# Two-layer cross-attention on one core: order of the first head of layer 2, and ACT's order in every head

### What is the reference?

```python
# layer 1
q, k, v = LN(x) @ Wq.T + bq, LN(c) @ Wk.T + bk, LN(c) @ Wv.T + bv
x = x + (softmax(q @ k.T) @ v) @ Wd.T + bd
# layer 2, 8 heads of 256
Q, K, V = heads(x @ Wq), heads(c @ Wk), heads(c @ Wv)
score = where(mask, Q @ K.T / sqrt(256), -inf)
out = concat_heads(softmax(score) @ V) @ Wo + x
return LN(out) * gamma + beta
```

### Which lines change?

In the first head of layer 2 the two weight pieces (A2, B1) go through the ring ahead of the values of batch 1 (V10, V11), whose loads, rounding and splitting are spread over later steps. PE does both absorbs of A at step 3 and the queries at step 4, and waits for the values only in head 1. ACT, DVE and POOL get orders to match; DVE adds the layer-1 output of batch 1 ahead of the block transpose of step 2. In all heads ACT rounds the step's PE product and does the exponential ahead of rounding the block fetched for two steps before, the weights of A are rounded and split at step 0 instead of 1, POOL splits weights ahead of the fetched block, and DVE moves `minimum` and `split_folded` forward. The absorb of A makes 192 columns instead of 256 in layer 2; the last 64 were a copy.

```diff
-(PC_A0, PC_B0, PC_A1, PC_KA0, PC_KR0, PC_V00, PC_V01, PC_KA1, PC_KR1, PC_V10, PC_V11) = range(11)
+(PC_A0, PC_B0, PC_A1, PC_KA0, PC_KR0, PC_V00, PC_V01, PC_KA1, PC_KR1, PC_A2, PC_B1, PC_V10, PC_V11) = range(13)
...
-         PC_KA1: 10, PC_KR1: 11, PC_V10: 13, PC_V11: 15}
+         PC_KA1: 10, PC_KR1: 11, PC_A2: 12, PC_B1: 13, PC_V10: 15, PC_V11: 17}
...
-    return 2 * h + (PC_V11 + 2)
+    return PC_A2 + 1 if isinstance(h, int) and h == 0 else 2 * h + PC_V11
...
+    if isinstance(h, int) and h == 0:
+        return PC_B1 + 1
...
-        return 2 * h + (PC_V11 + 2)
-    return 2 * h + (PC_V11 + 3)
+        return 2 * h + PC_V11
+    return 2 * h + (PC_V11 + 1)
...
-                sp.wait_ge(piece_split, 2 * h + PC_V11)
+                sp.wait_ge(piece_split, PC_A2 - 1 if h == 0 else 2 * h + (PC_V11 - 2))
...
-                sp.wait_ge(piece_split, 2 * h + (PC_V11 + 1))
+                sp.wait_ge(piece_split, PC_B1 - 1 if h == 0 else 2 * h + (PC_V11 - 1))
...
-            def body(h, first=0):
-                for j in range(first, QT if h == HEADS - 1 else 2 * QT):
+            def body(h):
+                for j in range(QT if h == HEADS - 1 else 2 * QT):
                     spill(h, j)
+                    if h == 0 and j == 2:
+                        values(PC_V10, 1, 0)
+                    if h == 0 and j == 4:
+                        values(PC_V11, 1, 1)
                     fetch(h, j)
-                    if j == 4 and h < HEADS - 2:
+                    if h == 0 and j == 0:
+                        load_b(0)
+                    if (j == 4 if h else j == 5) and h < HEADS - 2:
...
-            spill(0, 0)
-            values(PC_V10, 1, 0)
-            fetch(0, 0)
-            values(PC_V11, 1, 1)
-            spill(0, 1)
-            fetch(0, 1)
-            spill(0, 2)
...
-            fetch(0, 2)
-            spill(0, 3)
-            load_b(0)
-            fetch(0, 3)
-            body(0, first=QT)
-            for h in range(1, HEADS):
+            for h in range(HEADS):
...
-            def split_values(k, b):
-                pool.wait_ge(piece_split, k)
-                for g in range(2):
+            def split_values(k, b, halves=(0, 1)):
+                pool.wait_ge(piece_split, k + halves[0])
+                for g in halves:
...
+            split_weights(HI_OF[PC_A2], 1)
...
-            split_values(PC_V10, 1)
...
+            split_weights(HI_OF[PC_B1], 0)
...
-            split_weights(HI_OF[PC_V11] + 1, 1)
+            split_values(PC_V10, 1, (0,))
...
-            split_weights(HI_OF[PC_V11] + 2, 0)
+            split_values(PC_V10, 1, (1,))
...
                 for j in range(6 if last_head else 2 * QT):
+                    if j == 0 and not last_head:
+                        split_weights(2 * h + (HI_OF[PC_V11] - 1), 1)
+                    if j == 4 and not last_head:
+                        split_weights(2 * h + HI_OF[PC_V11], 0)
+                    if j == 2 and last_head:
+                        split_weights(2 * h + (HI_OF[PC_V11] - 1), 0)
                     if j < 2:
...
-                    if j == 1 and not last_head:
-                        split_weights(2 * h + (HI_OF[PC_V11] + 1), 1)
-                    if j == 4 and not last_head:
-                        split_weights(2 * h + (HI_OF[PC_V11] + 2), 0)
-                    if j == 2 and last_head:
-                        split_weights(2 * h + (HI_OF[PC_V11] + 1), 0)
...
-            def absorb(task, m):
...
-                dst = task_bank(task)[:, 0:DIM]
+            def absorb(task, m, width=DIM):
...
+                dst = task_bank(task)[:, 0:width]
...
-                    left, right = slice(k * DIM + m * P, k * DIM + (m + 1) * P), slice((DT + k) * DIM, (DT + k + 1) * DIM)
+                    left = slice(k * DIM + m * P, k * DIM + (m + 1) * P)
+                    right = slice((DT + k) * DIM, (DT + k) * DIM + width)
...
                     if j == QT:
-                        pe.wait_ge(piece_split, pieces_a(0))
-                        pe.wait_ge(task_free, task_no(0, 1))
-                        absorb(task_no(0, 2), 0)
-                        pe.wait_ge(piece_split, PC_V11 + 1)
+                        pe.wait_ge(piece_split, PC_KR1 + 1)
...
-                    if j == 5:
+                        pe.wait_ge(piece_split, pieces_a(0))
+                        for m in range(2):
+                            pe.wait_ge(task_free, task_no(0, m + 1))
+                            absorb(task_no(0, m + 2), m, CTX)
+                    if j == 4:
...
+                    if j == 5:
+                        folded_queries(task_no(0, 5), 0)
                     if j >= 6:
...
-                    if j == 4:
-                        absorb(task_no(0, 3), 1)
-                    if j == 5:
-                        folded_queries(task_no(0, 5), 0)
...
-                            absorb(None, j - 2)
+                            absorb(None, j - 2, CTX)
                         elif j == 4:
...
                     elif j < 6:
+                        if known and h == 1 and j == 2:
+                            pe.wait_ge(piece_split, PC_V11 + 1)
...
-            def round_a(task, m, scale):
+            def round_a(task, m, scale, width=DIM):
...
-                act.activation(a_hi[:, m, :], task_bank(task)[:, 0:DIM], ACT.Copy, scale=scale).then_inc(task_hi, 1)
+                act.activation(a_hi[:, m, 0:width], task_bank(task)[:, 0:width], ACT.Copy, scale=scale)\
+                    .then_inc(task_hi, 1)
...
-            def round_values(k, b):
+            def round_values(k, b, halves=(0, 1)):
...
-                for g in range(2):
+                for g in halves:
...
+            round_values(PC_V00, 0)
             exp(-1, 7)
...
-            round_values(PC_V00, 0)
...
                 for j in range(2 * QT):
-                    if j >= 2:
-                        round_moved(0, j - 2)
-                    if j == 2:
-                        round_values(PC_V10, 1)
                     if j == 3:
...
-                        round_weights(ring_count(PC_V11 + 1), 1)
+                    if j == 6:
+                        round_folded(task_no(0, 5), 0)
                     exp(0, j)
...
                     if j == 1:
+                        round_weights(ring_count(PC_A2), 1)
...
+                        round_a(task_no(0, 2), 0, -1.0 / 16, CTX)
+                        round_a(task_no(0, 3), 1, -1.0 / 16, CTX)
+                        round_weights(ring_count(PC_B1), 0)
                     if j == 4:
-                        round_a(task_no(0, 2), 0, -1.0 / 16)
-                        round_a(task_no(0, 3), 1, -1.0 / 16)
+                        round_queries(task_no(0, 4), 0, 0, 1)
                     if j == 5:
-                        round_weights(ring_count(PC_V11 + 2), 0)
-                        round_queries(task_no(0, 4), 0, 0, 1)
...
-                    if j == 6:
-                        round_folded(task_no(0, 5), 0)
                     if j >= 6:
...
+                    if j >= 2:
+                        round_moved(0, j - 2)
+                    if j in (4, 6):
+                        round_values(PC_V10, 1, (j // 2 - 2,))
...
                 for j in range(2 * QT):
-                    if j < 2:
-                        round_moved(h - 1, j + 6)
-                    elif not (last_head and j >= 6):
-                        round_moved(h, j - 2)
-                    if j == 1 and not last_head:
+                    task = None if last_head and (2 <= j < 6 or j == 7) else task_no(h, j)
+                    if j == 0 and not last_head:
...
-                        round_weights(16 * h + ring_count(PC_V11 + 1), 1)
+                        round_weights(16 * h + (ring_count(PC_V11 + 1) - 16), 1)
                     if j == (2 if last_head else 4):
...
-                        round_weights(16 * h + ring_count(PC_V11 + 2), 0)
+                        round_weights(16 * h + (ring_count(PC_V11 + 2) - 16), 0)
+                    if j == 2:
+                        round_folded(task_no(h, 1), 1)
+                    if j == 6 and not last_head:
+                        round_folded(task_no(h, 5), 0)
...
-                    exp(h, j)
-                    if not (last_head and (2 <= j < 6 or j == 7)):
-                        task = task_no(h, j)
+                    if task is not None:
                         if j == 0:
...
                         elif j < 4:
-                            round_a(task, j - 2, -1.0 / 16)
+                            round_a(task, j - 2, -1.0 / 16, CTX)
                         elif j == 4:
...
-                    if j == 2:
-                        round_folded(task_no(h, 1), 1)
-                    if j == 6 and not last_head:
-                        round_folded(task_no(h, 5), 0)
+                    exp(h, j)
+                    if j < 2:
+                        round_moved(h - 1, j + 6)
+                    elif not (last_head and j >= 6):
```

(29 more changed lines are left out.)

### Where does the old version spend its time?

One profiled execution on the slowest core, in us unless ns is written; L12 is line 12 of the kernel. 1 busy time (PEld: TensorE's weight loads), 2 busy tenths in 40 slices (PEclk: granted clock), 3 DMA queues, 4 the chain that ended last, 5 costly groups with the idle time before them and its releaser, 6 DMA issues.

```text
span 562.6 us, 7516 instructions
## 1 busy us (share of the span) xinstructions
PE 495.8 (88%) x2424; PEld 407.6 (72%) x2424; DVE 331.8 (59%) x679; ACT 285.8 (51%) x466; POOL 243.8 (43%) x136
## 2 busy tenths in 40 slices
PE   1989899655799998999899989998999899988992
PEld 1876787544678786888688768876887688867891
DVE  5999794326157545554656466646564656575457
ACT  3585674426254545654565364536454646445322
POOL 4557715633343535443544355335533563453004
PEclk9999999779699999999999989998999899999997
DMA  8420016634346556455554564465556545552002
GB/s 271 169 72 5 17 41 188 205 112 149 112 162 196 165 188 187 151 176 160 195 166 161 176 197 149 154 200 169 181 149 213 163 151 158 179 186 76 0 2 75
DMA packets 53911, 81.96 MB, mean 146 GB/s; under 512 B 5760, under 2 KB 43008, under 8 KB 53760
## 3 DMA queue, kind: packets, MB, share of 16 engines
q1 hardware_dynamic: 53600, 81.61, 45.9%
q10 hardware_dynamic: 288, 0.07, 0.1%
HBM read 49.16 MB, written 32.51 MB: 145 GB/s over the span
## 4 chain that ended last, share of the span: by engine, by line
PE 36%; DMA 26%; DVE 11%; issue 9%; ACT 8%; SPq 5%; POOL 2%; ACTq 0%; DVEq 0%; POOLq 0%
DMA probs_t_lo<-scratch 12%; PE ps_scores L593 10%; DMA scratch<-probs 10%; SPq L346 4%; ACT probs L946 3%; PE ps_o L615 3%; PE ps_o L617 3%; PE ps_o L618 3%; PE ps_o L616 3%; PE ps_o L619 3%; DVE probs L1284 2%; DMA scratch<-neg_scores 2%; DMA ring<-in_weights_a 2%; PE ps_turn L609 1%; PE ps_task L542 1%
## 5 line engine op out<-in xcount | busy, mean ns | idle before, releaser
L495 POOL TENSOR_TENSOR probs_t_lo<-probs_t_lo,probs_t_hi 128x1024 fp32r<-128x1024 f32 x60 | 144.2, 2404 | 237.3 <-ACT probs_t_hi L956 237.3
L956 ACT ACTIVATE probs_t_hi<-probs_t_lo 128x1024 fp32r<-128x1024 f32 x60 | 63.6, 1060 | 150.0 <-DMA probs_t_lo<-scratch 149.9
L615 PE MATMUL ps_o<-probs_t_hi,val_hi 128*128 128x512 f32 (+1 forms) x144 | 59.7, 414 | 3.9 <-DVE o_lo L1302 3.8
L618 PE MATMUL ps_o<-probs_t_hi,val_rem 128*128 128x512 f32 (+1 forms) x144 | 59.2, 411 | 0.0
L617 PE MATMUL ps_o<-probs_t_hi,val_lo 128*128 128x512 f32 (+1 forms) x144 | 59.2, 411 | 0.0
L616 PE MATMUL ps_o<-probs_t_lo,val_hi 128*128 128x512 f32 (+1 forms) x144 | 58.7, 408 | 0.0
L619 PE MATMUL ps_o<-probs_t_lo,val_rem 128*128 128x512 f32 (+1 forms) x144 | 58.4, 405 | 0.0
L1284 DVE STREAM_TRANSPOSE probs<-probs 128x1024 f32<-128x1024 f32 x30 | 37.0, 1235 | 32.4 <-ACT probs L946 32.4
L593 PE MATMUL ps_scores<-key_hi,q_hi 128*128 128x512 f32 x144 | 47.6, 412 | 4.9 <-DVE neg_scores L1260 3.2
L1284 DVE STREAM_TRANSPOSE neg_scores<-neg_scores 128x1024 f32<-128x1024 f32 x30 | 37.2, 1238 | 24.6 <-ACT neg_scores L946 24.6
L946 ACT ACTIVATE probs<-probs,row_min 128x1024 f32<-128x1024 f32 x30 | 34.3, 1144 | 25.3 <-DVE row_min L1277 25.3
(11 more groups left out here) (249 smaller groups left out, 1119.4 us busy)
## 6 DMA issues: line engine op xcount, KB each, us to landing
probs_t_lo<-scratch SPq DMA_DIRECT2D x240, 128.0 KB, 3.0
scratch<-neg_scores SPq DMA_DIRECT2D x30, 512.0 KB, 3.3
scratch<-probs SPq DMA_DIRECT2D x30, 512.0 KB, 3.1
ring<-in_weights_a SPq DMA_DIRECT2D x9, 512.0 KB, 5.2
ring<-in_weights_b SPq DMA_DIRECT2D x9, 512.0 KB, 5.0
ring<-in_keys_t SPq DMA_DIRECT2D x4, 512.0 KB, 3.2
ctx_raw<-in_context SPq DMA_DIRECT2D x2, 768.0 KB, 9.2
ring<-in_context SPq DMA_DIRECT2D x16, 96.0 KB, 2.2
```

Source lines behind the costliest of these rows:

```text
L495: nc.gpsimd.tensor_tensor(pt_lo[b][:, t, :, :], pt_lo[b][:, t, :, :].bitcast(f32), pt_hi[b][:, t, :, :].bitcast(f32), ALU.subtract).then_i ...
L615: pe.matmul(o0, val_hi[b][:, kt, :], hi, start=first, stop=False)
L618: pe.matmul(o1, val_rem[b][:, kt, :], hi, start=first, stop=False)
L956: act.activation(pt_hi[b][:, t, :, :], pt_lo[b][:, t, :, :].bitcast(f32), ACT.Copy)\
```

### How long did it take before?

| what | value |
|---|---|
| time, median of 3 runs | 560.67 us (556.06 to 561.2) |
| the profiled execution's own time | 564.36 us |
| its span in the profile | 562.6 us |
| PE busy | 495.8 us (88%) |
| DVE, ACT, POOL busy | 331.8, 285.8, 243.8 us |
| mean granted clock of PE | 0.957 |

### What was expected?

Past its start the kernel was taken as bound by PE, busy 88% of the span. Savings of 18.5 us in layer 2's first head and 6 us in later heads made 24.5 us off: 536 us, range 522 to 557 us.

### Did it help?

The kernel now needs 6.1% less time.

| | before | after |
|---|---|---|
| median of 10 runs | 560.66 us (554.27 to 564.88) | 525.40 us (522.01 to 530.34) |
| ratio, 95% interval | | 0.939 (0.9348 to 0.9431) |
| profiled execution, its span | 564.36, 562.6 us | 523.88, 522.1 us |
| PE busy, mean granted clock | 495.8 us (88%), 0.957 | 479.2 us (92%), 0.990 |

A forecast was written before the change was run, and what follows sets the result against it.

The forecast's parts named there:

- The waits of 6.6 and 8.0 us in the first head go: First head of layer 2: loading and splitting both weight pieces before batch 1's values should remove PE's two waits.
- 3 of the 4.9 us for the adds go: First head of layer 2: PE's 4.9 us wait for the adds of layer 1's output should shrink by 3 us.
- 4.9 us of lost clock come back: First head of layer 2: the low granted clock after PE's waits, losing about 2.1 and 2.8 us, should recover.
- 4 us come back, at the queue that spills and fetches tiles: First head: PE running ahead meets the spill and fetch of tiles in SP's queue; 4 us of gain lost again.
- the first head was to give 18.5 us: First head of layer 2: 22.5 us gained, less 4 us given back, leaves 18.5 us.
- The later heads give 6 us: Later heads: earlier weight split and exponential remove 6 of 9.5 us weight wait; the exponential may wait behind PE's product.
- The feared slow rate of 192 columns: A's products in 8 heads: 0.37 instead of 0.12 us each, costing 24 us; slower by over 1% had chance 0.09.
- The 3 us for the smaller work: A's 192-column products: at the unchanged rate, the narrower products would save some 3 us.

### Why was the prediction right, and which term was too small?

The kernel went from 560.66 to 525.40 us, a ratio of 0.939. The prediction was 536 us with 522 to 557 us as its range. **The main cause: PE no longer waits for the rest of the weights (`w_lo`), which POOL used to split too late: 14.6 us in the first head of layer 2 and 9.5 us in step 2 of heads 2 to 6. With the waits went stretches at half clock behind them, and PE's work took 5.4 and 11.5 us less there.** The two halves were run apart. With only the first head new the kernel took 543.8 us (ratio 0.9755), with only the later heads' orders new 539.5 us (0.9648), and the product is 0.941. With the weights of the later heads made late again, and nothing else, 15.9 us of the wait came back in heads 2 to 6 and the kernel took 546.5 us.

- *The waits of 6.6 and 8.0 us in the first head go, since the weights come through the ring ahead of the values.* Both are gone, and PE's idle time in that head fell from 21.1 to 6.0 us. The reason was only argued, and the trace of before speaks for another: the two weight pieces were loaded and rounded by 110.2 and 134.3 us, PE was ready for them at 114.6 and 135.8 us, and POOL split them from 118.8 and 140.9 us, each time behind a fetched block for which it had stood idle 6.7 and 5.6 us. By these times, an estimate, the weights ahead of the block on POOL would alone have taken away most of the 14.6 us. The change moved the pieces in the ring and on POOL together, and the two were not run apart.
- *3 of the 4.9 us for the adds go.* A little more did: 0.68 us are left.
- *4.9 us of lost clock come back.* PE's busy time in the first head fell by 5.4 us.
- *4 us come back, at the queue that spills and fetches tiles.* The size came out by luck. PE's new waits sum to 4.1 us, but only 1.5 us of it are for a fetched block; 2.0 us are for DVE, which has not yet freed the bank for A's product, and 0.65 us for DVE again. By these terms the first head was to give 18.5 us. It gave 20.5 between the two traces; with only the first head new the kernel fell by 13.6 us by medians, and head 1 behind it took 55.6 instead of 50.3 us.
- *The later heads give 6 us.* This is the step that failed: they gave 20.9 us between the two traces, and their orders alone took 17.9 us off the kernel's median (557.4 to 539.5 us). First, the prediction held back a third of the 9.5 us of waits, since the exponential was to be held up behind PE's product; all of it went. Second, the loss of clock was counted in the first head and put at nothing in the later ones, though the page's clock line before dips in three slices there. In that trace 3.4 us near half clock followed the wait in each of the five heads, about 1.7 us a head or 8.5 us, an estimate; in the kernel with only the first head new, which kept the waits, three of the five heads had such a stretch. Busy PE fell by 11.5 us for the same work; some 3 us of that are not explained by these stretches.
- *What the orders are worth by themselves.* This is known only within bounds. The early split of A's weights, added alone to the kernel with the new first head, took heads 2 to 6 from 267.3 to 259.7 us, half of the way to 251.9 us. Taken alone out of the changed kernel, its lack cost them 17.9 us, more than all the old orders together. So the orders work on each other. With only the exponential and the fetched block changed about on ACT, heads 2 to 6 took 252.5 instead of 251.9 us; whether PE's product ahead of the exponential or DVE's order makes the rest was not run apart.
- *The feared slow rate of 192 columns.* Not seen: such products start 0.111 us apart, where 256 columns start 0.118 us apart. The price came from a row at a granted clock of 0.50: the eight transposes that took 1.97 us there took 1.09 us after the change, at 1.00. The 3 us for the smaller work weren't there either: 0.007 us on 96 products is 0.7 us, an estimate from these two spacings.

### What carries over to other kernels?

Where an engine waits once per loop for an operand that another engine could have made a step earlier, look at the clock behind the wait too, and price both together: in heads 2 to 6 of the kernel before the waits came to 9.5 us and the lower clock to about 8.5 us. Before you change the order of loads, look in the trace whether the operand was there and only stood behind other work in an engine's program. Where the two halves of a change sit in separate stretches of the trace, run each alone: here their gains nearly added up, but one half gave 5 us back in the stretch next to it. An order on one engine is tuned against the orders on the others: moving ACT's alone back, with DVE's new one left in place, left the kernel at 551.0 us, where moving all back left it at 543.8 us.

### What did the runs show of the hardware?

- DVE stood still beside POOL in some operations. With ACT's old order and DVE's new one, a 64x256 subtraction with both inputs in SBUF took 2.50 instead of 0.42 us, and a 64x256 cast 2.45 instead of 0.28 us; each ended within 0.3 us of the end of a POOL subtraction of 2.4 to 2.6 us. PE then waited 2.0 us in each of five heads. The Trainium skill, page "SBUF — State Buffer", section "Who interferes with whom", says that a DVE instruction with two inputs in SBUF contends with a GpSimd one that reads SBUF, over a port pair that they share and that one of them holds while the other blocks. The trace agrees for the subtraction, to the length of POOL's operation; the cast has one input, and why it stood still no run shows.
- The clock does not follow the length of a wait alone. In the kernel before, waits of 1.7 to 2.1 us in heads 2 to 6 had stretches near half clock behind them (0.97 on the mean); in the kernel with ACT's old order, DVE's new one and early weights, waits of 2.0 us in the same heads had none (1.00). In the kernel with only the first head new, at the same place of the loop, a wait of 2.33 us had a granted clock of 1.00 behind it in head 2, and one of 1.15 us had 0.51 in head 3. What makes the difference was not settled.
